# Four graph layers on one core: the relational layers sum all 25 target tiles by masks, none by gathered rows

### Which function is being tuned?

```
def _L2_gnn_ref(h, weights, loop_w, bias, src, dst, etype):      # 8 relations
    node_norm = where(in_deg > 0, 1.0 / maximum(in_deg, 1.0), 0.0)
    for l in range(2):
        xb = h.reshape(N, 8, 12)
        transformed = einsum('nbi,rbio->rnbo', xb, weights[l]).reshape(8, N, 96)
        msg = transformed[etype, src] * node_norm[dst][:, None]
        agg = segment_sum(msg, dst, num_segments=N)
        h_new = agg + h @ loop_w[l] + bias[l]
        h = relu(h_new) if l < 1 else h_new
    return h
```

### What was edited?

The six gathered tiles become mask tiles like the other 19. Their groups, the one-hots, the rings, the table of chunk bounds and the code that fills it go. The pass over all edges covers 25 tiles, and its sums take five banks in place of four. In the first layer the check of codes and counts covers all 25 tiles: six a turn of the loop in place of four.

```diff
-GT = 6
-TD = NT - GT
-GG = 12
...
-            over = dacc[:, 0:TD, :]
+            over = dacc[:]
...
-            CPK = 4
-            CLAST = TD - CPK * (KK - 1)
+            CPK = 6
+            CLAST = NT - CPK * (KK - 1)
...
-                    SPOT = {6: (0, 0), 10: (0, 1), 14: (1, 0), 18: (1, 1)}
+                    SPOT = {3: (0, 0), 6: (0, 1), 10: (1, 0), 13: (1, 1), 17: (2, 0), 20: (2, 1)}
...
-                                    digits(2 * par + c, k, kk * CPK)
+                                    digits(3 * par + c, k, kk * CPK)
...
-                                if t % 3 == 1 and t < 24:
-                                    i, q = t // 12, t // 3 % 4
-                                    above_three(kk * CPK + (par * 2 + i), q, kk * (4 * CPK) + (8 * par + 4 * i + q))
+                                if t % 2 == 0 and t < 24:
+                                    i, q = t // 8, t // 2 % 4
+                                    above_three(kk * CPK + (par * 3 + i), q, kk * (4 * CPK) + (12 * par + 4 * i + q))
...
-                            for t in range(SLOTS, TD):
+                            for t in range(SLOTS, NT):
                                 e.wait_ge(s_mask, (t - SLOTS + 1) * R)
                                 load_code(e, t)
...
-                            def gathers(first, at, g, k):
-                                e.tensor_copy(gidx[:, k, :], rowidx[:, bass.ds(chunk_at(e, first, at), GG)]).then_inc(s_gidx[k], 1)
...
-                                for j in range(GG):
-                                    e.indirect_dma_start(ggot[:, k, j, :], None, table_dram[:, :],
-                                                         bass.IndirectOffsetOnAxis(ap=gidx[:, k, j:j + 1], axis=0)
-                                                         ).then_inc(s_ggot[k][g // EARLY], 16)
...
-                            def products(g, k):
-                                for j in range(GG):
-                                    mm = e.matmul(gacc[g % 2], goh[:, k, j, :], ggot[:, k, j, :], start=(k == 0 and j == 0), stop=False,
-                                                  skip_group_check=True)
-                                mm.then_inc(s_gused[k], 1)
...
-                                    for t in range(TD):
+                                    for t in range(NT):
                                         for k in range(2):
                                             mm = e.matmul(rest[:, t // 5, (t % 5) * D:(t % 5 + 1) * D], oh[:, t * P:(t + 1) * P],
                                                           got[:, k * D:(k + 1) * D], start=False, stop=False, skip_group_check=True)
...
-                            for t in range(TD):
+                            for t in range(NT):
                                 tile(t)
                                 if t == 0:
                                     irregular_edges()
-                                for g, k in groups_behind(t):
-                                    if (g, k) == (EARLY, 0):
-                                        e.reg_mov(m[1], 0)
-                                    group(g, k)
-                            for g, k in groups_behind(TD):
-                                group(g, k)
...
-                                    if t == 1 and r >= MR:
-                                        if r == MR:
-                                            e.wait_ge(s_used, n + 1)
-                                        rest_added(r - MR)
+                                    if 0 <= t * R + r - (R + MR) < NRB:
+                                        rest_added(t * R + r - (R + MR))
```

More of the change, by code:

```diff
@@ L50 @@
 ROW_BOUND = (D + 1) * 1.01
-GT = 6
-TD = NT - GT
-GG = 12
 SLOTS = 3
-NCHG = -(-NCH // GG) * GG
 EXP_LOW = math.exp(-10.0)
@@ L105, in gnn_kernel @@
         irregular = sb("irregular", [P, 1], F32)
-        gather_tab = sb("gather_tab", [1, NT, 2], I32)
         flat = sb("flat", [P, NP], F32)
@@ L126, in gnn_kernel @@
         dinv = sb("dinv", [P, NT], F32)
-        gi = sb("gi", [NT, 2], I32)
         onehots = sb("onehots", [P, 2 * GRP * (P + WC)], BF16)
@@ L145, in gnn_kernel @@
         woff = sb("woff", [P, NW], F32)
-        gc = sb("gc", [NT, 2], F32)
         ones = sb("ones_row", [1, P], F32)
@@ L281, in _ @@
                     c(e.tensor_scalar(low[:], low[:], ROUND_UP, -ROUND_UP, ALU.add, ALU.add))
-                    c(e.tensor_copy(gc[:, 0:1], low[:, 0:1]))
-                    c(e.tensor_scalar(gc[:, 1:2], mb[:, 1, WPT - 1:WPT], 0.5, 0.25, ALU.mult, ALU.add))
                     c(e.tensor_tensor(mb[:, 1, :], mb[:, 1, :], mc[:, 0:WPT], ALU.subtract))
@@ L362, in gnn_kernel @@
             s_zero = sem("cnt_zero")
-            s_prep, s_xt, s_xone, s_xall, s_xread, s_gtab, s_gtab_in = (
-                sem("cnt_" + k) for k in ("prep", "xt", "xone", "xall", "xread", "gtab", "gtab_in"))
+            s_prep, s_xt, s_xone, s_xall, s_xread = (
+                sem("cnt_" + k) for k in ("prep", "xt", "xone", "xall", "xread"))
             PARTS = [slice(0, NT - 2), slice(NT - 2, NT - 1), slice(NT - 1, NT)]
@@ L472, in _ @@
                     degrees(1)
[L473 to L482, removed]
                     rows_scaled(1)
@@ L626, in _ @@
                     row(NT - 1)
-                    e.wait_ge(s_gtab, 1)
-                    e.dma_start(gather_tab[:], gi[:, :]).then_inc(s_gtab_in, 16)
         edge_ctx.close()
@@ L768, in _ @@
                         e.wait_ge(s_stored[k], 32 * NT)
-                    e.wait_ge(s_gtab_in, 16)
                     def load_code(t, c, read_before):
@@ L857, in any_digit @@
                         odd = code[:, 0, 0:NP // 4]
-                        e.wait_ge(s_read, TD + 1)
+                        e.wait_ge(s_read, NT + 1)
                         e.scalar_tensor_tensor(odd, bad[:], 16, bad[:], ALU.logical_shift_right, ALU.bitwise_or).then_inc(s_any, 1)
@@ L864, in any_digit @@
                         e.wait_ge(s_any, 3)
-                        e.wait_ge(s_over, 4 * TD)
+                        e.wait_ge(s_over, 4 * NT)
                         c_(e.tensor_copy(most[:, 0:1], three_in[:]))
@@ L1333, in gnn_kernel @@
             mask = sb("mask", [P, MR, NT, P], F16)
[L1334 to L1339, removed]
+            rowidx = sb("rowidx", [P, NCH], I32)
+            dstf = sb("dstf", [P, NCH], F32)
+            node = sb("node", [P, NP], F32)
+            oh = sb("oh", [P, NP], F16)
             got = sb("got", [P, 2 * D], F16)
             idx = sb("idx", [P, 1], I32)
[L1342 to L1345, removed]
+            edge_in = sb("edge_in", [P, 3, NCH], I32)
             zero = sb("zero", [P, 512], F16)
@@ L1356, in gnn_kernel @@
             s_edges, s_const = sem("l2_edges"), sem("l2_const")
-            scratch = ggot[:].rearrange("p k g d -> p (k g d)").bitcast(I32)
-            src_em, dst_em, typ_em = (scratch[:, k * NCH:(k + 1) * NCH] for k in range(3))
+            src_em, dst_em, typ_em = (edge_in[:, k, :] for k in range(3))
             def load_edges(e):
@@ L1365, in constants @@
                 c = Chain(e, s_const)
[L1366 to L1369, removed]
                 c(e.memset(zero[:], 0.0))
                 e.wait_ge(s_edges, 48)
-                c(e.tensor_copy(dstf[:, 0:NCH], dst_em))
+                c(e.tensor_copy(dstf[:], dst_em))
                 c(e.tensor_scalar(src_em, src_em, float(R), None, ALU.mult))
-                c(e.tensor_tensor(rowidx[:, 0:NCH], typ_em, src_em, ALU.add))
-                c(e.iota(node[:], [[1, TD * P]], base=0, channel_multiplier=0, allow_small_or_imprecise_dtypes=True))
+                c(e.tensor_tensor(rowidx[:], typ_em, src_em, ALU.add))
+                c(e.iota(node[:], [[1, NP]], base=0, channel_multiplier=0, allow_small_or_imprecise_dtypes=True))
             s_load = sem("l2_load")
@@ L1440, in degrees_scaled @@
                     c(e.tensor_scalar(rds[:], rdeg[:], power[:], None, ALU.mult))
-                    c(e.tensor_scalar(rdk[:, 0:TD], rds[:, 0:TD], keep[:], None, ALU.mult))
-                    e.tensor_copy(rdk[:, TD:], rds[:, TD:]).then_inc(s_sc, 1)
+                    e.tensor_scalar(rdk[:], rds[:], keep[:], None, ALU.mult).then_inc(s_sc, 1)
                 if layer == 0:
@@ L1555, in flags @@
                                     c(e.tensor_scalar(rds[:], rdeg[:], power[:], None, ALU.mult))
-                                    c(e.tensor_scalar(rdk[:, 0:TD], rds[:, 0:TD], keep[:], None, ALU.mult))
-                                    c(e.tensor_copy(rdk[:, TD:], rds[:, TD:]))
+                                    c(e.tensor_scalar(rdk[:], rds[:], keep[:], None, ALU.mult))
                                 def lows(t0, t1):
@@ L1709, in gnn_kernel @@
                     s_free, s_acc = (sem(nm + k) for k in ("free", "acc"))
[L1710 to L1716, removed]
+                    s_oh, s_idx, s_g, s_used = (sem(nm + k) for k in ("oh", "idx", "g", "used"))
```

(131 more changed lines are left out.)

### What did one profiled run look like?

How to read it: one execution, slowest core, us unless ns; L and a number is a source line. 1 busy time by engine, 2 the same in 40 slices (tenths; PEclk the granted TensorE clock), 3 DMA queues, 4 the chain that set the end, 5 groups by cost and what they waited for, 6 DMA issues and landing times. The chain is left out here.

```text
span 3063.5 us, 63275 instructions
## 1 busy us (share of the span) xinstructions
PE 2495.9 (81%) x21713; PEld 1814.2 (59%) x21714; DVE 2202.0 (72%) x4727; ACT 1221.0 (40%) x2285; POOL 533.3 (17%) x936
## 2 busy tenths in 40 slices
PE   4999998999999967777677677787786777777797
PEld 2555555999999821111112366676673666776797
DVE  8999998655656579999998465566564655665645
ACT  2888886333333279999996200000012000000123
POOL 1111110000000010000000433433414334334100
PEclk9999999999999978888987787888787878887798
DMA  2333333110101041111112311111133111111340
GB/s 73 131 128 131 143 138 130 34 34 23 44 23 34 6 120 38 37 37 37 37 38 98 113 48 49 48 49 51 45 56 143 39 53 44 49 51 44 88 194 17
DMA packets 95193, 206.50 MB, mean 67 GB/s; under 512 B 21620, under 2 KB 61172, under 8 KB 94880
## 3 DMA queue, kind: packets, MB, share of 16 engines
q1 hardware_dynamic: 80544, 182.38, 17.0%
q0 software_dynamic: 14464, 21.44, 3.8%
HBM read 118.17 MB, written 84.76 MB: 66 GB/s over the span
## 5 line engine op out<-in xcount | busy, mean ns | idle before, releaser
L1804 PE MATMUL l_bank<-tab,mask 128*128 128x192 f16 x7600 | 796.4, 265 | 291.4 <-issue 280.4
L1804 PEld LDWEIGHTS l_bank<-tab,mask 128*128 128x128 f16 x7600 | 694.0, 105 | 389.8 <-issue 377.2
L1395 DVE TENSOR_SCALAR mask<-code 128x1600 int32<-128x1600 int32 x304 | 540.9, 1813 | 468.2 <-remote 393.3
L1776 POOL DMA_INDIRECT ggot<-table_dram,gidx x432 | 411.9, 953 | 148.5 <-issue 123.9
L1277 DVE SCALAR_TENSOR_TENSOR pr<-ex,cring 128x1568 f32<-128x1568 f32 x200 | 355.8, 1779 | 14.9 <-DMA cring<-c_dram 10.3
L1204 PE MATMUL score<-qa,ka 96*128 (+1 forms) x800 | 229.4, 386 | 146.4 <-DVE least L1270 130.0
L1204 PEld LDWEIGHTS score<-qa,ka 96*128 96x128 f16 x800 | 54.1, 103 | 380.8 <-DVE least L1270 185.3
L816 PE MATMUL sums<-onehots,ct 128*128 128x192 f16 x3125 | 265.9, 249 | 13.8 <-issue 5.3
L816 PEld LDWEIGHTS sums<-onehots,ct 128*128 128x128 f16 x3125 | 262.2, 99 | 17.3 <-issue 10.9
L816 PE MATMUL sums<-u,ct 128*128 128x192 f16 x3125 | 259.1, 246 | 0.0
L816 PEld LDWEIGHTS sums<-u,ct 128*128 128x128 f16 x3125 | 258.0, 98 | 0.0
(11 more groups left out here) (341 smaller groups left out, 2828.7 us busy)
## 6 DMA issues: line engine op xcount, KB each, us to landing
code<-code_dram SPq DMA_DIRECT2D x38, 800.0 KB, 4.3
code_dram<-flat SPq DMA_DIRECT2D x100, 200.0 KB, 1.9
ct_dram<-ct SPq DMA_DIRECT2D x25, 800.0 KB, 3.6
c_dram<-flat SPq DMA_DIRECT2D x25, 800.0 KB, 3.3
ct_again<-ct_dram SPq DMA_DIRECT2D x25, 800.0 KB, 16.8
cring<-c_dram SPq DMA_DIRECT2D x200, 98.0 KB, 1.9
table_dram<-tab SPq DMA_DIRECT2D x50, 384.0 KB, 2.3
flat<-code_dram SPq DMA_DIRECT2D x19, 800.0 KB, 4.3
```

The costliest lines, as they stand in the source:

```text
L1395: e.tensor_scalar(turned.rearrange("p (s q d) -> p s q d", q=NQ, d=DQ // 2), words.rearrange("p (q s d) -> p s q d", q=NQ, d=DQ // 2), abs ...
L1776: e.indirect_dma_start(ggot[:, k, j, :], None, table_dram[:, :], bass.IndirectOffsetOnAxis(ap=gidx[:, k, j:j + 1], axis=0)).then_inc(s_ggo ...
L1804: mm = e.matmul(acc[k][:, 0:2 * D], mask[:, r % MR, s, :], tab[:, s, r, :], start=(r == 0 and s == 0), stop=(r == R - 1 and s == NT - 1))
```

### How long did it take before?

| What | us |
|---|---|
| Median of 3 runs (3047.96 to 3053.4) | 3051.39 |
| Span of the profiled execution | 3063.5 |
| TensorE busy in it | 2495.9 (81%) |
| VectorE busy | 2202.0 (72%) |
| ScalarE busy | 1221.0 (40%) |
| GpSimd busy | 533.3 (17%) |
| Mask products of both relational layers (line 1804), busy | 796.4 |
| Masks of both relational layers (line 1395), busy | 540.9 |
| Indirect gathers of both relational layers (line 1776), busy | 411.9 |

### What happened to the run time?

The kernel now needs 8.7% less time.

The changed kernel takes 2784.68 us (median), the kernel before 3049.68 us beside it: a ratio of 0.9131, 95% interval 0.9116 to 0.9145. The forecast was 2773 us, with 2745 to 2825 as the range. One of the four runs of the changed kernel took 10504.72 us, which no trace here explains; it counts as a slow run, so the ratio goes by the other three (2783.28 to 2784.72 us).

A forecast was written before the change was run, and what follows sets the result against it. The prediction took TensorE, starved by gather bursts before, to stay the relational layers' limit, not arithmetic. Two layers at 417 us instead of 556 save 278 us; 3051 - 278 gives 2773 us, range 2745 to 2825.

The forecast's parts named there:

- The bursts starve TensorE; the cost is theirs: Relational layers: where a gather burst ends, TensorE got through 33 products instead of 124, so the gather bursts starve it.
- By whatever road: Relational layers: left open how gather bursts starve TensorE; the rows say only that the two coincide.
- 25 tiles at 16.5 us and 5 us at the start make 417 us a layer: Each relational layer: 25 mask tiles, 412 us, plus about 5 us at the start: 417 us against 556.
- Six more tiles of checks cost about 3 us in the first layer: First layer: checks of six more tiles fit in gaps of VectorE and ScalarE, with an estimated 3 us lost.
- The table of chunk bounds saves about 2 us ahead of it: Before the first layer: dropping the table of chunk bounds saves perhaps 2 us.
- 2773 us in all: Whole kernel: predicted time 2773 us, range 2745 to 2825, chance 0.95 for faster by over 0.2%.
- The saving of 278 us: Two relational layers: each 139 us less, 417 against 556, together 278 us.
- The strongest way to the other side: Relational layers: every tile brings thin stretches; 25 tiles at 29.3 us, 732 a layer, kernel about 3400; chance of slower 0.04.

### Why was the prediction right, and where its total was off?

The time before was not lost in arithmetic, and not in waits that the program wrote. It was lost because bursts of mostly twelve indirect DMAs (gathers), started one behind the other by GpSimd, starve TensorE, from about 6 us behind a burst's start to about 2.3 us behind its end. With the 216 gathers a layer put back into the changed kernel, and nothing that reads them, it took 3184.74 us instead of 2784.68. With only the gathers taken out of the kernel before, it took 2629.2 us instead of 3051.33. In layer 0 of the kernel before, the trace shows no other engine's work behind 142.0 us of the idle time before TensorE's mask products, and a late mask behind 0.6 us.

Point by point:

- *The bursts starve TensorE; the cost is theirs.* Right, and now shown: 11.0 us a burst in the changed kernel with gathers nobody reads, and 221 us a layer in the kernel before. Of the 221, 198 are 18 bursts at that price; some of the rest comes of each layer's first 36 gathers, which ran there in one row. The prediction had only seen that thin stretches and bursts coincide.
- *"By whatever road".* TensorE works off some 70 to 80 pairs of weight load and product at full rate, and then gets few. With products twice as wide the thin stretch began after as many pairs, but at 12 to 13 us instead of 6, and a burst cost about 5 us (an estimate; that kernel took 2988.0 us). Same-sized plain DMAs in bursts, and half as many indirect ones spread 3.5 us apart, cost nothing (2785.36 and 2779.84 us). But the row of plain DMAs lasted only 6.33 us, about as long as TensorE runs on anyway, and a longer one was not tried. What in a row of indirect DMAs holds the instructions up was not found.
- *25 tiles at 16.5 us and 5 us at the start make 417 us a layer.* Right: 417.7 and 418.3 us. TensorE stayed the limit, with 609 products in 50 us at a granted clock of 1.00 and VectorE busy for 45.5 of the 50.
- *Six more tiles of checks cost about 3 us in the first layer.* Right: its products run from 524.7 to 1061.8 us where they ran from 525.1 to 1059.6, so 537.1 us against 534.5.
- *The table of chunk bounds saves about 2 us ahead of it.* Too much: the first layer starts 0.4 us earlier. This hardly counts.
- *2773 us in all.* Off by 11.7 us, within the range. The step that missed is the last subtraction. It is 3051 - 278 alone, without the 3 us and the 2 us of the two points above, which nearly cancel. The saving of 278 us was read from a profiled execution with a span of 3063.5 us and taken from a median of 3051 us. The spans differ by 280.6 us, as the sum said; the measured medians by 265.0 us. The profiled execution of before was some 14 us longer than the timed median beside it (3049.68), that of after was not. Why it was longer was not tested; beside one of the experiments the kernel before took 3073.63 us.
- *The strongest way to the other side, thin stretches that every tile brings, at 3400 us.* It fell: with all unrolled products and code loads in place, and only the gathers out, a layer of the kernel before took 335 us for its 19 tiles, 17.6 us a tile with all the rest.

The Trainium skill, "Runtime: NRT & Kernel Launch", section "Instruction fetch mechanics", says that each engine fetches its instructions in blocks of 16 KiB, 256 at a time, over a DMA queue of its own. The trace agrees on the size: 157 instruction packets with 2.57 MB on the page of after, 16.4 KB each. But the thin stretch begins at one place behind the start of a burst, after 72 to 76 pairs. The packets of that queue, in the run with the gathers put back, fell anywhere from 6 us before a burst's first gather to 5 us behind it; so a block that merely ends does not explain it.

### What carries over to other kernels?

When an engine with a long instruction stream goes thin with "issue" as the only reason, look at what the other engines start at that time, and test it by putting that work back alone, with nobody waiting for it. Indirect DMAs in a tight row can cost TensorE nearly as much time as GpSimd takes to start them: here 12 of them took GpSimd 14.7 us and cost TensorE 11 us, as much as 134 products, so dense masked products that do more arithmetic were the cheaper way. Half as many, spread out, cost nothing here, so spreading them deserves a try before they are replaced. So do rows short enough to end within the work that TensorE has in hand: by 1.25 us a gather, 2.3 us behind the last and 6 us in hand, these would be rows of up to three (an estimate; not run).

### What did the runs show of the hardware that was not expected?

- A burst of 12 indirect DMAs, 1.25 us apart, let TensorE run for about 6 us and then cut it to 18 to 21 products in ten microseconds, where it makes 124. Full rate came back 2.2 to 2.3 us behind the end of the last gather. Twelve plain DMAs of 48 KB within 6.33 us did not slow it.
- The start of the thin stretch is counted in instructions, not in time: 72 to 76 pairs with products of 192 columns (about 6 us), 74 to 83 with 384 (12.1 to 13.5 us).
- The granted clock fell in the thin stretch, to 0.64 over ten microseconds in the kernel before and to 0.69 with the gathers put back, and stayed low for some microseconds behind it: 0.53 from 1811 to 1815 us with the gathers put back, near the lower of its two levels (1.2 GHz), then 1.00 to 1821 us. In those ten microseconds 98 products were made instead of 124, so part of a burst's price is paid after it.
- Without the gathers' price the kernel before, with its six gathered tiles, would be the faster of the two: with the gathers left out, and so without the sums of those tiles, it took 2629.2 us against 2784.68.
